# Cross-attention kernel, projection stage: normed units turned by transposing DMAs as half floats, low parts of weights and context on VectorE, projection and attention in one block

## The edit

In the projection stage a normed unit is no longer turned by TensorE. ScalarE copies `kn` to a half float, GpSimd makes the half float of what is left, and one transposing DMA on SyncE's queue turns both halves (8 tiles of 128x128) into `t16`. ScalarE and VectorE make `e_hi` and `e_lo` of them three units later. `kn` is scaled by 2^12 (in the root). ScalarE now makes the high parts and VectorE the low parts of all weight and context pieces. `ps_u` has six banks instead of four, and `ps_t` is gone. All 160 units are unrolled in one list; in the second batch the value units come last, those of the 512 latent tokens last of all. Projections and attention are in one block: the first attention loads go out when the arena is free, and TensorE, ScalarE and VectorE wait at the start of the attention for no stores.

```diff
-    UNITS = 2 * NKV * KT + NQC * QT
-    NORM_AT = {0: 0, 1: 1, 3: 2, 4: 3}
-    SPREAD_AT = {2: 0, 3: 1, 5: 2, 6: 3}
+    RU = 6
+    LAG_E = 3
+    LO_PARTS = 2
+    SPECIAL = 3
+    SCALE = 2.0 ** 12
...
+        xt = rows[:, 0:2 * D].rearrange("p (r d) -> p r d", r=2)
+        n16 = rows[:, 2 * D:3 * D].bitcast(F16).rearrange("p (r h c) -> p r h c", r=2, h=2)
+        t16 = sb("t16", [P, 3, 2 * HPC, P], F16)
-        ps_u = ctx.enter_context(nc.psum_tensor("ps_u", [P, 4, CW], F32))
-        ps_t = ctx.enter_context(nc.psum_tensor("ps_t", [P, 2, CW], F32))
+        ps_u = ctx.enter_context(nc.psum_tensor("ps_u", [P, RU, CW], F32))
...
+        for b in range(NB):
+            base = b * (2 * NKV + NQC)
+            keys = [(b, "k", c, t, base + c) for c in range(NKV) for t in range(KT)]
+            if b < NB - 1:
+                UNITS += keys + [(b, "v", c, t, base + NKV + c) for c in range(NKV) for t in range(KT)]
+                UNITS += [(b, "q", c, CT + t, base + 2 * NKV + c) for c in range(NQC) for t in range(QT)]
+            else:
+                UNITS += keys + [(b, "q", c, CT + t, base + NKV + c) for c in range(NQC) for t in range(QT)]
+                for half in (range(CT), range(CT, KT)):
+                    UNITS += [(b, "v", c, t, base + NKV + NQC + c) for c in range(NKV) for t in half]
...
 # SyncE, after each unit
+                if s - 1 in NTH:
+                    n = NTH[s - 1]
+                    sp.wait_ge(s_l16, n + 1)
+                    if n >= 3:
+                        sp.wait_ge(s_elo, OUT[NORMED[n - 3]] + 1)
+                    sp.dma_start(t16[:, n % 3, :, :], n16[:, n % 2, :, :].rearrange("p h c -> p (h c)"),
+                                 transpose=True).then_inc(s_turn[n % 3], 16)
+                if s == ARENA_LEFT + 1:
+                    sp.wait_ge(s_unit, ARENA_LEFT + 1)
...
+                    loads.first(sp)
 # GpSimd
-                nc.gpsimd.tensor_scalar(hi, raw, 1.0, 1.0, ALU.mult, ALU.mult).then_inc(s_hi, 1)
-                pool.wait_ge(s_hi, done)
-                nc.gpsimd.tensor_tensor(lo, raw, hi.bitcast(F32), ALU.subtract).then_inc(s_lo, 1)
+                    pool.wait_ge(s_h16, n + 1)
+                    nc.gpsimd.tensor_tensor(n16[:, n % 2, 1, :], kn[:, n % 2, :], n16[:, n % 2, 0, :], ALU.subtract)\
+                        .then_inc(s_l16, 1)
 # TensorE
-            def transposes(m, free):
-                pe.wait_ge(s_elo, free)
-                for h in range(HPC):
-                    last = nc.tensor.transpose(ps_t[:, m % 2, h * P:(h + 1) * P],
-                                               kn[:, m % 2, h * P:(h + 1) * P], ident[:, :])
-                last.then_inc(s_tr, 1)
 # ScalarE
+                for rws in cut(hi, 2):
+                    nc.scalar.activation(hi[:, rws, :], raw_of(i, hi)[:, rws, :], ACT.Copy).then_inc(s_hi, 1)
...
+            for s in range(NU + LAG_E + 1):
...
+                    nc.scalar.activation(kn[:, n % 2, :], ps_u[:, s % RU, :], ACT.Square).then_inc(s_sq, 1)
+                if s - 1 in NTH:
+                    n = NTH[s - 1]
+                    act.wait_ge(s_kn, n + 1)
+                    if n >= 2:
+                        act.wait_ge(s_turn[(n - 2) % 3], turned(n - 2))
+                    nc.scalar.activation(n16[:, n % 2, 0, :], kn[:, n % 2, :], ACT.Copy).then_inc(s_h16, 1)
+                for u in out_of(s - 1):
+                    store(u, 1)
+                if s - LAG_E in NTH:
+                    out_hi(s - LAG_E)
 # VectorE
-                nc.vector.scalar_tensor_tensor(e_lo[:, m % 2, :], ps_t[:, m % 2, :], wqs[:, 0:1],
-                                               e_hi[:, m % 2, :].bitcast(F32), ALU.mult, ALU.subtract)\
-                    .then_inc(s_elo, 1)
+                if kind == "k":
+                    nc.vector.tensor_copy(e_lo[:, o % 2, :], t_lo).then_inc(s_elo, 1)
+                    return
+                nc.vector.scalar_tensor_tensor(e_lo[:, o % 2, :].bitcast(F32), t_hi, wqs[:, 0:1],
+                                               e_hi[:, o % 2, :].bitcast(F32), ALU.mult, ALU.subtract).then_inc(s_rest, 1)
+                nc.vector.scalar_tensor_tensor(e_lo[:, o % 2, :], t_lo, wqs[:, 0:1], e_lo[:, o % 2, :].bitcast(F32),
+                                               ALU.mult, ALU.add).then_inc(s_elo, 1)
+            def split_lo(i):
+                hi, lo = split_target(i)
+                for h, rws in enumerate(cut(hi, 2)):
+                    dve.wait_ge(s_hi, 2 * i + h + 1)
+                    nc.vector.tensor_tensor(lo[:, rws, :], raw_of(i, hi)[:, rws, :], hi[:, rws, :].bitcast(F32),
+                                            ALU.subtract).then_inc(s_lo, 1)
 # attention, TensorE (likewise ScalarE and VectorE without stores_done)
-            stores_done(pe)
+                        if isinstance(k, int) and k == 0 and t < 2:
+                            pe.wait_ge(loads.s_elo, banks[t * NCH + c])
```

More of the change, by code:

```diff
@@ L53, in split_matmul, with projections @@
     return nc.tensor.matmul(out, w_lo, x_hi, start=False, stop=stop)
-def projections(nc, x, ctx_t, w_kvq, q_norm, k_norm, ident, xt, arena_a, arena_b, loads, s_st, k_s, v_s, q_s):
+def projections(nc, sems, x, ctx_t, w_kvq, q_norm, k_norm, ident, rows, arena_a, arena_b, loads, s_st, k_s, v_s, q_s):
     NKV = KVH // HPC
@@ L118, in projections @@
         s_ssum = sem("a_ssum")
+        s_sqrt = sem("a_sqrt")
         s_rs = sem("a_rs")
-        s_dv = sem("a_dv")
[L121 to L126, removed]
+        s_kn = sem("a_kn")
+        s_h16 = sem("a_h16")
+        s_l16 = sem("a_l16")
+        s_turn = [sem(f"a_turn{r}") for r in range(3)]
+        s_ehi = sem("a_ehi")
+        s_rest = sem("a_rest")
+        s_elo = loads.s_elo
+        s_dv = sem("a_dv")
         s_lnv = sem("a_lnv")
         s_lnq = sem("a_lnq")
+        s_lnr = sem("a_lnr")
         s_xn = sem("a_xn")
@@ L133, in projections @@
         s_xlo = sem("a_xlo")
-        block = ctx.enter_context(nc.Block())
         w_view = w_kvq.rearrange("(j p) n -> p j n", p=P)
[L138 to L146, removed]
+        UNITS = []
@@ new lines, in projections @@
+        NU = len(UNITS)
+        NCHUNK = NB * (2 * NKV + NQC)
+        FIRST = [min(u for u in range(NU) if UNITS[u][4] == c) for c in range(NCHUNK)]
+        FINAL = [max(u for u in range(NU) if UNITS[u][4] == c) for c in range(NCHUNK)]
+        COLUMN = [0] * NCHUNK
+        for b, kind, c, t, ch in UNITS:
+            COLUMN[ch] = {"k": c, "v": NKV + c, "q": 2 * NKV + c}[kind]
+        NORMED = [u for u in range(NU) if UNITS[u][1] != "v"]
+        NTH = {u: n for n, u in enumerate(NORMED)}
@@ new lines, in projections @@
+        OUT = {}
+        for s in range(NU + LAG_E):
+            if s - LAG_E in NTH:
+                OUT[s - LAG_E] = len(OUT)
+            if s < NU and s not in NTH:
+                OUT[s] = len(OUT)
+        B1 = NU // NB
+        CTX_LEFT = max(u for u in range(B1) if UNITS[u][3] < CT)
+        ARENA_LEFT = max(u for u in range(NU) if UNITS[u][3] < CT)
+        NORM_AT = {0: 0, 2: 1, 5: 2, 7: 3, B1 - 6: 4, B1 - 4: 5, B1 + 1: 6, B1 + 3: 7}
+        SPREAD_AT = {2: 0, 4: 1, 7: 2, 9: 3, B1 - 2: 4, B1: 5, B1 + 3: 6, B1 + 5: 7}
@@ new lines, in projections @@
+        ITEMS = [("w", 0, 0, -1), ("c", 0, 0, -1), ("w", 0, 1, -1), ("c", 0, 1, 0), ("c", 0, 2, 1), ("c", 0, 3, 3),
+                 ("w", 1, 0, 5), ("w", 1, 1, 6)]
+        CTX_WITH = [2 * NKV + 1 + 2 * p for p in range(CP)]
+        for c in range(2, NCHUNK):
+            ITEMS += [("w", c, p, FINAL[c - 2] + p) for p in range(WP)]
+            if c in CTX_WITH:
+                ITEMS.append(("c", 1, CTX_WITH.index(c), FINAL[c - 2] + 3))
+        READY = {item[:3]: i for i, item in enumerate(ITEMS)}
@@ L148, in tokens @@
+        SPLIT_AT = {}
+        for i, item in enumerate(ITEMS):
+            SPLIT_AT.setdefault(item[3], []).append(i)
+        LOAD_AT = {}
+        for i in range(2, len(ITEMS)):
+            LOAD_AT.setdefault(ITEMS[i - 2][3] + 1, []).append(i)
         def tokens(t):
-            if t < SC // P:
+            if t < CT:
                 return kvc_hi, kvc_lo, slice(t * P, (t + 1) * P)
[L152 to L156, removed]
@@ L163, in split_target @@
             return kvc_hi[:, :, cols], kvc_lo[:, :, cols]
[L165 to L201, removed]
@@ L203, in _, with raw_of, cut, wait_split @@
-        @block.gpsimd
-        def _(pool):
-            pool.sem_inc(s_lo, ITEMS)
+        def raw_of(i, like):
+            return stage[:, i % 2, :].rearrange("p (j n) -> p j n", j=like.shape[1])
+        def cut(piece, parts):
+            n = piece.shape[1] // parts
+            return [slice(h * n, (h + 1) * n) for h in range(parts)]
+        def wait_split(eng, i):
+            if i < SPECIAL:
+                eng.wait_ge(s_flo, 2 * (i + 1))
+            else:
+                eng.wait_ge(s_lo, LO_PARTS * (i + 1 - SPECIAL))
@@ new lines, in turned, with sync, load, load_rows @@
+        def turned(n):
```

(177 more changed lines are left out.)

390 lines of the change are left out of this document (144 added, 246 removed).

## The computation

```python
def xattn(latents, context, Wq, Wk, Wv, Wo, q_norm_w, k_norm_w):
    kv = jnp.concatenate([context, latents], axis=1)            # 1024 + 512 tokens
    q = rms_norm(heads(latents @ Wq), q_norm_w)
    k = rms_norm(heads(kv @ Wk), k_norm_w)
    v = heads(kv @ Wv)
    scores = jnp.einsum('bhgqd,bhkd->bhgqk', grouped(q), k) / sqrt(128)
    out = jnp.einsum('bhgqk,bhkd->bhgqd', softmax(scores), v)
    return merge(out) @ Wo

x = x + xattn(layernorm(x), ctx, ...)
x = x + ffn(layernorm(x), A, B, Wr)   # 64 experts of rank 16, the top 16 gated by softmax
return x
```

## Where the time went without the edit

| what | value |
|---|---|
| median of 3 runs | 2684.05 us (2676.99 to 2684.1) |
| the profiled execution | 2681.27 us, its span 2679.5 us |
| PE busy | 2583.9 us, 96% |
| PEld busy | 2093.4 us, 78% |
| DVE busy | 1623.5 us, 61% |
| POOL busy | 1511.3 us, 56% |
| ACT busy | 1215.9 us, 45% |
| mean granted TensorE clock | 0.991 |
| projection units | about 13 us to 982 us of the span |

### Its profile

One profiled execution on the slowest core, in us unless ns is written; L12 is line 12 of the kernel. 1 busy time (PEld: TensorE's weight loads), 2 busy tenths in 40 slices (PEclk: granted clock), 3 DMA queues, 4 the chain that ended last, 5 costly groups with the idle time before them and its releaser, 6 DMA issues. The chain is left out here.

```text
span 2679.5 us, 36400 instructions
## 1 busy us (share of the span) xinstructions
PE 2583.9 (96%) x11392; PEld 2093.4 (78%) x11392; DVE 1623.5 (61%) x2785; ACT 1215.9 (45%) x1908; POOL 1511.3 (56%) x1860
## 2 busy tenths in 40 slices
PE   6999999899999988999999999999999999998999
PEld 5888888688888866788887788887887888886777
DVE  6431244453114447877787777777877787773642
ACT  3211122222112237766666666666666666662210
POOL 4210455531035506877878778778787787783421
PEclk9999999999999999999999999999999999999999
DMA  6443455553445659999999999999999999992411
GB/s 201 137 134 95 149 181 181 159 176 115 124 130 177 223 168 206 225 207 209 223 195 222 208 210 213 213 206 219 194 225 209 207 217 209 210 197 49 140 48 40
DMA packets 1084536, 472.35 MB, mean 176 GB/s; under 512 B 817089, under 2 KB 1005505, under 8 KB 1084353
## 3 DMA queue, kind: packets, MB, share of 16 engines
q1 hardware_dynamic: 912800, 382.04, 64.2%
q10 hardware_dynamic: 171552, 88.10, 11.1%
HBM read 180.62 MB, written 88.08 MB: 100 GB/s over the span
## 5 line engine op out<-in xcount | busy, mean ns | idle before, releaser
L1150 DVE TENSOR_REDUCE mx<-ps_s 128x1 f32<-128x512 f32 x768 | 527.7, 689 | 261.5 <-PE ps_s L53 258.7
L980 POOL TENSOR_SCALAR arena_a<-pt 128x512 fp32r<-128x512 f16 x756 | 467.7, 619 | 373.7 <-PE ps_o L53 293.1
L1095 ACT ACTIVATE ps_s<-ps_s,nm 128x1536 f32<-128x1536 f32 x256 | 387.9, 1515 | 332.1 <-DVE nm L1179 332.1
L1142 DVE SCALAR_TENSOR_TENSOR rows<-ps_s,ri,rows 128x512 f16<-128x512 f32 (+1 forms) x512 | 517.3, 1010 | 18.3 <-ACT rows L1105 17.3
L982 POOL TENSOR_SCALAR arena_b<-pt 128x512 fp32r<-128x512 f16 x768 | 475.5, 619 | 8.1 <-PE ps_o L53 7.1
L1105 ACT ACTIVATE rows<-ps_s,ri 128x512 f16<-128x512 f32 (+1 forms) x512 | 432.7, 897 | 96.7 <-DVE ri L1160 95.8
L217 POOL TENSOR_SCALAR w_hi<-stage_a 128x2048 fp32r<-128x2048 f32 x46 | 88.7, 1929 | 568.9 <-PE ps_u L53 528.4
L51 PE MATMUL ps_s<-arena_a,arena_b 128*128 128x512 f32 x768 | 307.2, 400 | 31.4 <-DVE rows L1142 25.4
L51 PE MATMUL ps_o<-arena_a 128*128 128x512 f32 x768 | 304.5, 396 | 9.9 <-POOL arena_b L982 6.8
L51 PE MATMUL ps_u<-w_hi,kvx_hi 128*128 128x512 f32 x768 | 306.7, 399 | 2.8 <-DVE e_lo L513 2.8
L53 PE MATMUL ps_s<-arena_a,arena_b 128*128 128x512 f32 x768 | 304.4, 396 | 0.0
(11 more groups left out here) (147 smaller groups left out, 4426.8 us busy)
## 6 DMA issues: line engine op xcount, KB each, us to landing
stage_a<-in_w_kvq SPq DMA_DIRECT2D x48, 1024.0 KB, 5.9
q_hi_s<-e_hi ACTq DMA_DIRECT2D x64, 256.0 KB, 2.5
q_lo_s<-e_lo ACTq DMA_DIRECT2D x64, 256.0 KB, 2.8
arena_b<-q_hi_s SPq DMA_DIRECT2D x64, 256.0 KB, 3.2
arena_b<-q_lo_s SPq DMA_DIRECT2D x64, 256.0 KB, 3.2
w_raw<-in_wo SPq DMA_DIRECT2D x64, 256.0 KB, 3.7
k_hi_s<-e_hi ACTq DMA_DIRECT2D x48, 256.0 KB, 2.4
k_lo_s<-e_lo ACTq DMA_DIRECT2D x48, 256.0 KB, 2.8
```

What stands on the lines that cost most here:

```text
L980: nc.gpsimd.tensor_scalar(pt_hi[:, y % 2, :], pt16[:, n % 2, j, :], 1.0, 1.0, ALU.mult, ALU.mult).then_inc(s_chi, 1)
L1095: nc.scalar.activation(whole, whole, ACT.Exp, bias=nm[:, t % 2:t % 2 + 1], accum_out=rs[:, t % 2, 0:1]).then_inc(s_exp, 1)
L1142: nc.vector.scalar_tensor_tensor(p16[:, t % 2, 1, part.start * CW:part.stop * CW], ps_s[:, t % 2, part, :].rearrange("p c q -> p (c q)"), ...
L1150: nc.vector.reduce_max(mx[:, t % 2, i:i + 1], ps_s[:, t % 2, chunks(t // QT, t % QT)[i], :], AX.X)\
```

## Forecast, written ahead of the run

The prediction took TensorE to bound the projection stage: 2684 us, less 49 for transposes, less 17 for pauses, plus 2 for DMA collisions, gives 2620 us, with a range of 2600 to 2662 us.

## Timing with the edit

The kernel after takes 2596.49 us (median of 4 runs, 2594.65 to 2598.76), before 2681.41 us in the same comparison (2676.99 to 2684.1).

What follows compares the result with a forecast made beforehand.

Steps and rivals of the forecast that it cites:

- What bounds the stage: Projection stage, query units: TensorE busy for all 120 us at full clock, so what leaves it comes off the end.
- The price of a turn: Projection stage: four transposes cost TensorE 0.43 us a unit, so 112 units give back 48 to 49 us.
- The pauses: Batch seam and start of attention: new order and single block should remove about 17 us of TensorE's waits.
- 2 us set aside for collisions of DMAs: Projection stage, query units: 2 us added to the forecast time for collisions on the nearly full DMA engines.
- The added load: Query unit of about 5.3 us: VectorE needs 4.2 us and DMA 4.8 us, 1.5 of it for the transposing DMA.
- the forecast way to a slower kernel: Query units: a transpose keeps DMA engines its whole 4.2 us, giving 2761 us; chance of slower by over 0.3%: 0.11.

## Looking back

### Why the time fell by 85 us and not by 64

**The main cause.** The projection stage is bound by TensorE, and 448 transposes left it. With the turn alone put back on TensorE the kernel took 2650.2 us against 2596.5: 54 us of the 85 (49 by the ratios). The other 30 or so are pauses of TensorE, and more than half of them had one small cause, a pass of VectorE over 128x4 numbers (divide by 128, add the epsilon) that the change folds into ScalarE's root. With this pass folded away, and nothing else changed, the kernel before went from 2681.1 to 2661.6 us.

**What bounds the stage: right.** The forecast said that what leaves TensorE in the projection stage comes off the end. TensorE was busy for all of a stretch of query units, before and after, and the steady unit went from 5.93 to 5.44 us (taken as 5.7 and 5.3, since the matmuls follow each other after 0.227 us and not after 0.21 to 0.22).

**The price of a turn: somewhat low.** Four transposes were taken as 0.43 us a unit, from eight that stand in a row in another stage and take 0.87 us. Between matmuls four cost 0.49 us, the difference of 5.93 and 5.44 us: 55 us for 112 units, 6 more than the forecast 49. That difference also holds whatever the change from matmul to transpose and back costs; no run shows that part by itself.

**The pauses: the step that failed.** The forecast took 17 us off for pauses of TensorE, all of them at the seam between the batches and in the gap ahead of the attention, and took those of the first eight units as nothing. In these eight units TensorE took 66.1 us and now takes 48.9, which is 14 us of pauses beside 3 of transposes. The busy share of the stretch showed it (PE 53.7 of 64 us, clock 0.95), but only a steady stretch, the seam and the end were looked at. With the 6 us above and 2 us set aside for collisions of DMAs that did not show, this makes the 22 us by which the traces (86 us less) differ from the forecast 64: 6 + 14 + 2. Of the 23.5 us between the forecast time and the measured one, 2.6 are only that the forecast reckoned from 2684.05 us and the comparison measured 2681.41.

The 17 us themselves came out right in size, about 11 at the seam and 7 in the gap, but in part by luck. They were put down to the new order and the single block. Of the 11 us at the seam, 6 also go when only the small pass is folded away, in the old order. Of the 7 in the gap, the dropped waits for the stores are worth 3 at most.

**How the pauses came about.** GpSimd made the low parts of the pieces in passes of 4.6 us. During such a pass an operation of VectorE with its data in SBUF can stand still: the small pass over 512 numbers, 0.17 us when free, lasted up to 4.1 us, and 2.68 us at the seam. It stood in the chain of squares, sums, root and `kn`; TensorE wants `kn` for its transposes right behind the next unit, and paused for up to 5.3 us. Behind such pauses its granted clock fell to 1.2 GHz, for some 6 us of the first 64 and for 10 us at the seam. Folding the pass away brought the clock of the first stretch from 0.95 to 1.00 and 11.4 us there alone.

**What did not matter.** That the low parts went from GpSimd to VectorE closed no pause by itself: with the turn on TensorE and the small pass folded away, the kernel takes 2650.2 us with them on VectorE and 2647.2 us on GpSimd. Where the turn is by DMA it is worth 10.8 us (2607.3 with them on GpSimd, 2596.5 on VectorE). There the new half-float passes of VectorE work from SBUF and are held (median 1547 ns in place of 752), and GpSimd's own half-float pass waits behind its low parts (3.1 us at the seam). Which of these costs the 10.8 us is not shown. So the move pays for something that the turn by DMA brings, and doesn't gain on its own. Six banks in place of four gave nothing (2595.4 us with four against 2596.5). Nor did leaving out the wait for the stores ahead of the attention (2594.9 us with it put back, though the gap in its trace is 2.7 us longer). That gap shrank chiefly because the last units are value units: the transposes of the last query unit, a wait of 2.8 us for its `kn` and one of 4.3 us for its store are no longer there. This is read from the traces; the order was not run alone.

**The first theory fell in part.** Set up before the experiments, it said that GpSimd's low parts hold `kn` up, and that they had to leave GpSimd. The first half stands. The second doesn't, once the small pass is folded away. Taking the transposes out of the kernel before (2624.1 us, 57 less) closed no pause on balance, for the edit made `e_lo` an operation on SBUF alone, which was held up to 3.5 us in its turn; the rows of x then came late. Folding the small pass as well then gave only 3 us more. A gain of 19 us in one kernel was 3 in the other, so the savings do not simply add up: another late operation takes over.

**The added load: somewhat low, and without cost.** Forecast were 4.8 of 5.3 us of DMA and 4.2 us of VectorE for a query unit. Measured over 120 us were 98% and 98.2 us, that is 5.3 and 4.5 us of 5.44. A transposing DMA added about 1.9 us of the DMA engines (5.3 less the 58% of 5.93 us before), where 1.5 were forecast, and so they had 2% left and not 10%. (The forecast also counted 12.5 MB of other loads in the stretch that it scaled from, where the 54 loads of 256 KB listed there are 14.2 MB; this changes its 1.5 us by less than 0.1.) The transposing DMA landed after 7.0 us there (4.4 over the whole kernel), longer than in the attention, and TensorE did not wait for it, since its result is taken three units, 16 us, later. So the forecast way to a slower kernel, DMA engines kept for the whole landing time, did not come to pass: one such DMA was issued every 5.44 us though each took 7.0 to land.

**What stays open.** 14 us between the medians (19 by the ratios, 16 in the traces) lie between the kernel before with the small pass folded away (2661.6) and the one with the new order, one block, unrolled units and ScalarE's high parts but the turn on TensorE and low parts on GpSimd (2647.2). The traces place them: 7 us in the gap ahead of the attention, and 7 us at the seam, where the step from the last query unit to the first key unit takes 13.0 us in the one and 5.9 in the other. At the seam of the old order GpSimd needed 6.5 us for a piece, and TensorE also stood for 3 to 5 us at the end of the batch loop with nothing in the profile to wait for; unrolling and the earlier cut of pieces were not run apart. Nor was the kernel with the small pass kept and GpSimd's low parts moved away, so that GpSimd's passes hold it up rests on the rows of the trace (equal ends, 0.17 against up to 4.1 us) and on what folding it away gained.

### What to carry to other kernels

Before summing a change, read the busy share and the clock of every stretch of the limiting engine, the first units too: pauses there are part of what a change can give back. A long GpSimd pass beside a VectorE operation that works in SBUF can cost that operation many times its own length; look at the maximum beside the median of its duration, and fold such small passes into another engine's instruction, or read the operand from PSUM. When one engine's work goes to the DMA, compare the DMA engines' busy time for a unit with the unit's pace, and the landing time with the lag to its use: here 5.3 of 5.44 us and 7.0 of 16 us cost nothing.

### What the hardware showed beyond that

- VectorE's 128x4 pass took 170 to 4101 ns, and of the 128x1024 scaling of the rows of x the mean fell from 2108 to 812 ns when GpSimd's low parts were gone. The sums over 512 columns (667 to 690 ns) and the passes with an operand in PSUM (`e_lo` from `ps_t` 677 to 694 ns for keys, `kn` 691 to 693) kept their length beside the same GpSimd passes.
- The Trainium skill, "SBUF — State Buffer", section "Who interferes with whom", names copies, casts and scalar passes in a two-port mode, and operations with two SBUF inputs, as those that contend, and says that `tensor_reduce` never does on this chip. The rows agree: `e_lo` from `kn` and `e_hi` 677 to 3506 ns, from `ps_t` and `e_hi` 677 to 694 ns, the sums 667 to 690 ns.
